# Displacement stage of a two-layer metaformer: POOL sums the channel tiles of x one image ahead, VectorE scales and turns the next image before the turns on the way back

### What is the reference?

```python
def _displace(x, off_int):        # each of 48 groups of 8 channels is shifted by its own (dx, dy)
    ...
def _L1_conv_ref(x, offset):
    off_round = jnp.round(offset)
    disp = _displace(x.reshape(B, P, cpp, h, w), off_round.astype(jnp.int32)).reshape(B, C, h, w)
    sub = offset - lax.stop_gradient(off_round)
    kernel = jnp.exp(-jnp.sum((field[None] + sub[:, None, None, :]) ** 2, axis=-1) / (2.0 * SIGMA ** 2))
    kernel = kernel / jnp.sum(kernel, axis=(1, 2), keepdims=True)       # 5 x 5 taps, separable
    return depthwise_conv(disp, kernel)
def _ln_c(v, eps=1e-6):           # over the channels
    m, s = jnp.mean(v, axis=1, keepdims=True), jnp.var(v, axis=1, keepdims=True)
    return (v - m) / jnp.sqrt(s + eps)
def _binarize_weights_groupwise(W):   # 5 groups of output rows: sign(W_g - mean(W_g))
    ...
x = x + _L1_conv_ref(_ln_c(x), L1_conv_offset)
t = _to_tokens(x)
t = t + _L1_ffn_ref(_ln_t(t), L1_ffn_W1, L1_ffn_b1, L1_ffn_W2, L1_ffn_b2)
```

### What was edited?

POOL adds the three channel tiles of each image of the displacement into one (`sum_tiles_d`), and TensorE takes the mean from this one tile. x gets a second buffer (`xd`) and is loaded one image earlier. rstd is written to `ph` in PSUM instead of SBUF, and scaling reads it there. VectorE's order becomes: turns to y of d, scaling and turning of d+1, turns back of d-1, centring of d+2. The weights' ten group sums are taken three or four at a time after the centring of iterations 1 to 3, in place of five at a time before the centring of iterations 1 and 2; the product for their totals moves from iteration 2 to 4; the ten signs go three or four at a time behind the copies of y in iterations 4 to 6, in place of five at a time in front of them in iterations 4 and 5. The first mean of image 1 stands behind the last down product instead of behind the ninth. Left out of the diff are the semaphores' declarations, and waits on their new counts for the first layer's weights and for the first up product.

```diff
@@ -964,7 +964,9 @@
 MAGIC = 1.5 * 2.0 ** 23
 NMAT = 2 * CT * PPG
 MOVED = tuple(range(FFN_B, B)) + tuple(range(FFN_B))
-SUM_IN, TOTAL_IN, SIGN_IN = (1, 2), 2, (4, 5)
+SUM_IN = ((), (0, 1, 2), (3, 4, 5), (6, 7, 8, 9), (), (), (), ())
+TOTAL_IN = 4
+SIGN_IN = ((), (), (), (), (0, 1, 2), (3, 4, 5, 6), (7, 8, 9), ())
 SETUP_STEPS = 19
 
 
@@ -1016,12 +1018,14 @@
         xh = (put("xh_0", [P, CT, HW], "shared", 0, F32R), put("xh_1", [P, CT, HW], "shared", 5 * TILE, F32R))
         xl = (put("xl_0", [P, CT, HW], "shared", 3 * TILE, F32R), put("xl_1", [P, CT, HW], "shared", 8 * TILE, F32R))
         xsum = (put("xsum_0", [P, HW], "shared", 6 * TILE), put("xsum_1", [P, HW], "shared", 4 * TILE))
+        xsum_d = (xsum[0], put("xsum_d", [P, HW], "shared", 19 * TILE // 2))
         gl = (put("gl_0", [P, AHEAD, HW], "shared", 7 * TILE, F32R), put("gl_1", [P, AHEAD, HW], "shared", 11 * TILE, F32R))
         gh = (put("gh_0", [P, AHEAD, HW], "shared", 11 * TILE, F32R), put("gh_1", [P, AHEAD, HW], "shared", 0, F32R))
         g = put("g", [P, 2, HW], "shared", 15 * TILE)
         mats = put("mats", [P, NMAT, P], "shared", 0)
         blocks = put("blocks", [P, NMAT, SIDE], "shared", NMAT * P * 4)
         work = put("work", [P, NMAT, SIDE], "shared", NMAT * (P + SIDE) * 4)
+        xd = (xn, put("xn_d", [P, CT, HW], "shared", NMAT * (P + 2 * SIDE) * 4))
         td = put("td", [P, CT, HW], "shared", 11 * TILE)
         te = put("te", [P, CT, HW], "shared", 14 * TILE)
         off_all = put("off_all", [P, NPOS * 2], "shared", 15 * TILE)
...
@@ -1119,13 +1124,17 @@
             def load_d(d):
                 if d == 0:
                     sp.wait_ge(split_lo, HALVES * FFN_B)
+                elif d == 1:
+                    sp.wait_ge(down_full, DOWNS - AHEAD + 1)
+                    nc.sync.sem_inc(top_seen, 1)
+                    sp.wait_ge(mean_d, HALVES)
                 else:
-                    sp.wait_ge(centered_d, HALVES * d)
+                    sp.wait_ge(centered_d, HALVES * (d - 1))
                 if B - FFN_B <= d < B:
                     sp.wait_ge(stored, 16 * (MOVED[d] + 1))
                 if d == B:
                     sp.wait_ge(stored_d, 16 * (B - FFN_B + 1))
-                sp.dma_start(xn[:], X[MOVED[d] if d < B else 0]).then_inc(x_in_d, 16)
+                sp.dma_start(xd[d % 2][:], X[MOVED[d] if d < B else 0]).then_inc(x_in_d[d % 2], 16)
 
             def finish_d(d):
                 sp.wait_ge(added_d, CT * (d + 1))
@@ -1158,18 +1167,20 @@
                     sp.wait_ge(up_full, UPS)
                     for q in range(GROUPS):
                         load_w1(1, q)
-                    load_d(1)
                 finish(f)
-            sp.wait_ge(down_full, DOWNS)
-            load_w2(1)
+            load_d(1)
             load_d(2)
             spread_top(LAST[0])
+            load_d(3)
             finish(LAST[0])
             sp.dma_start(xres[:], X[MOVED[0]]).then_inc(xres_in_d, 16)
             for d in range(B):
-                if d + 3 <= B:
-                    load_d(d + 3)
-                elif d + 3 == B + 1:
+                if d + 4 <= B:
+                    load_d(d + 4)
+                if d == 0:
+                    sp.wait_ge(down_full, DOWNS)
+                    load_w2(1)
+                if d + 3 == B + 1:
                     sp.wait_ge(centered_d, HALVES * (B + 1))
                     sp.wait_ge(stored_d, 16 * (B - FFN_B + 2))
                     sp.dma_start(xn[:], X[1]).then_inc(x_loaded, 16)
...
@@ -1296,24 +1307,23 @@
                             mean_of_d(0)
                         if f == LAST[0] and k == 4:
                             var_of_d(0)
-                        if f == LAST[0] and k == 8:
+                        if f == LAST[0] and k == MT - 1:
                             mean_of_d(1)
 
             def mean_of_d(d):
-                pe.wait_ge(x_in_d, 16 * (d + 1))
                 if d == 0:
                     pe.wait_ge(up_read, UPS)
                     pe.wait_ge(top_eps[0], FFN_B)
                 else:
-                    pe.wait_ge(ln_read_d, HALVES * d)
+                    pe.wait_ge(normed_d, HALVES * d)
                 if d == TOTAL_IN + 2:
-                    pe.wait_ge(summed, 2 * (GROUPS + 1))
+                    pe.wait_ge(summed, 4 * GROUPS)
                     mm(ph[0][:, 0:2 * GROUPS], ones[:], wsum[:].rearrange("p j q -> p (j q)"), start=True, stop=True).then_inc(sums_full, 1)
-                    pe.wait_ge(means_done, GROUPS + 3)
-                for h in range(HALVES):
-                    for t in range(CT):
-                        last = mm(ph[h][:], mean_w[:], xn[:, t, half(h)], start=t == 0, stop=t == CT - 1)
-                    last.then_inc(mean_d, 1)
+                pe.wait_ge(x_summed_d, d + 1)
+                for h in ((1, 0) if d == TOTAL_IN + 2 else range(HALVES)):
+                    if h == 0 and d == TOTAL_IN + 2:
+                        pe.wait_ge(means_done, GROUPS + 3)
+                    mm(ph[h][:], mean_w[:], xsum_d[d > 0][:, half(h)], start=True, stop=True).then_inc(mean_d, 1)
 
             def var_of_d(d):
                 for h in range(HALVES):
...
@@ -1409,7 +1419,7 @@
                 for h in range(HALVES):
                     act.wait_ge(var_full, HALVES * n + h + 1)
                     if f == FIRST[1] + 1:
-                        act.wait_ge(normed_d, HALVES * (B + 1))
+                        act.wait_ge(rstd_d, HALVES * (B + 1))
                     elif n > 0:
                         act.wait_ge(normed, HALVES * n)
                     af(rstd[:, half(h)], ph[h][:], ACT.Ln, bias=eps_t[:, 0:1]).then_inc(ln_read, 1)
@@ -1525,11 +1535,9 @@
                 act.wait_ge(means_done, q + 1 if layer == 0 else GROUPS + 3)
                 af(w1[:, :, group(HID, q)], raw1[:, :, group(HID, q)], ACT.Sign, bias=wmean[:, 0, q:q + 1]).then_inc(signed1, 1)
 
-            def sign2(layer):
+            def sign2(layer, q):
                 act.wait_ge(means_done, GROUPS + 1 if layer == 0 else GROUPS + 3)
-                for q in range(GROUPS):
-                    last = af(w2[:, :, group(DM, q)], raw2[:, :, group(DM, q)], ACT.Sign, bias=wmean[:, 1, q:q + 1])
-                last.then_inc(signed2, 1)
+                af(w2[:, :, group(DM, q)], raw2[:, :, group(DM, q)], ACT.Sign, bias=wmean[:, 1, q:q + 1]).then_inc(signed2, 1)
 
             def square_of_d(d, h):
                 act.wait_ge(centered_d, HALVES * d + h + 1)
@@ -1543,14 +1551,13 @@
                 for h in range(HALVES):
                     act.wait_ge(var_d, HALVES * d + h + 1)
                     if d > 0:
-                        act.wait_ge(normed_d, HALVES * d)
+                        act.wait_ge(rstd_d, HALVES * d)
                     else:
                         act.wait_ge(normed, HALVES * FFN_B)
                     af(rstd[:, half(h)], ph[h][:], ACT.Ln, bias=(eps_c if d < B else eps_t)[:, 0:1]).then_inc(ln_read_d, 1)
                 for h in range(HALVES):
                     act.wait_ge(ln_read_d, HALVES * d + h + 1)
-                    r = rstd[:, half(h)]
-                    af(r, r, ACT.Exp, scale=-0.5).then_inc(rstd_d, 1)
+                    af(ph[h][:], rstd[:, half(h)], ACT.Exp, scale=-0.5).then_inc(rstd_d, 1)
 
             def read_x(d, t):
                 for j in range(2):
...
@@ -1604,15 +1612,15 @@
                     if t < HALVES:
                         square_of_d(d + 1, t)
                 rstd_of_d(d + 1)
-                if d == SIGN_IN[0]:
-                    for q in range(GROUPS):
-                        sign1(1, q)
-                if d == SIGN_IN[1]:
-                    sign2(1)
                 for t in range(CT):
                     read_y(d, t)
                     if d == B - 1 and t < HALVES:
                         take_high(FIRST[1], t)
+                for j in SIGN_IN[d]:
+                    if j < GROUPS:
+                        sign1(1, j)
+                    else:
+                        sign2(1, j - GROUPS)
 
             for m in range(MT):
                 if m == MEAN_BEFORE:
...
@@ -1847,20 +1853,20 @@
                 last.then_inc(mats_done, 1)
 
             def center_of_d(d, h):
-                dve.wait_ge(x_in_d, 16 * (d + 1))
-                dve.wait_ge(mean_d, HALVES * d + h + 1)
+                dve.wait_ge(x_in_d[d % 2], 16 * (d // 2 + 1))
+                dve.wait_ge(mean_d, HALVES * d + (HALVES if d == TOTAL_IN + 2 else h + 1))
                 if d > 0:
                     dve.wait_ge(ta_done, CT * d)
                 else:
                     dve.wait_ge(gelu_done, MT * LAST[0] + CT)
-                v.tensor_tensor(xc[:, :, half(h)], xn[:, :, half(h)],
+                v.tensor_tensor(xc[:, :, half(h)], xd[d % 2][:, :, half(h)],
                                 ph[h][:].unsqueeze(1).broadcast_to([P, CT, T]), ALU.subtract).then_inc(centered_d, 1)
 
             def scale_of_d(d):
                 for h in range(HALVES):
```

(58 more changed lines are left out.)

### What did one profiled run look like?

How to read it: one execution, slowest core, us unless ns; L and a number is a source line. 1 busy time by engine, 2 the same in 40 slices (tenths; PEclk the granted TensorE clock), 3 DMA queues, 4 the chain that set the end, 5 groups by cost and what they waited for, 6 DMA issues and landing times. The chain is left out here.

```text
span 3851.7 us, 54128 instructions
## 1 busy us (share of the span) xinstructions
PE 3366.8 (87%) x16186; PEld 2323.2 (60%) x16186; DVE 3419.9 (89%) x3630; ACT 2522.6 (65%) x4515; POOL 2546.9 (66%) x2023
## 2 busy tenths in 40 slices
PE   6988989898988889798988989898779999789998
PEld 3565655565565566555555555666547776457776
DVE  3999999998999899899989999999957887786886
ACT  5867675776768577766857776686535555575553
POOL 3898897988898798889888897989901100351110
PEclk7999999998999999999999999999989999899999
DMA  3020220202021120202021120202030123451112
GB/s 134 10 102 18 86 86 19 86 18 90 14 102 36 69 85 18 87 18 94 18 95 38 65 87 17 86 18 94 1 107 33 50 73 127 176 200 50 62 39 84
DMA packets 81627, 259.13 MB, mean 67 GB/s; under 512 B 15213, under 2 KB 24045, under 8 KB 73093
## 3 DMA queue, kind: packets, MB, share of 16 engines
q1 hardware_dynamic: 80516, 254.04, 18.5%
q10 hardware_dynamic: 768, 1.05, 0.1%
HBM read 213.12 MB, written 41.95 MB: 66 GB/s over the span
## 5 line engine op out<-in xcount | busy, mean ns | idle before, releaser
L791 POOL TENSOR_TENSOR slot<-dtu,b_rep 128x512 f32<-128x512 f32 x1152 | 1453.7, 1276 | 283.9 <-PE ysum L386 282.8
L643 ACT ACTIVATE state<-dt,aneg 128x512 f32<-128x512 f32 x1152 | 780.6, 688 | 380.6 <-DVE slot L889 353.6
L386 PE MATMUL ysum<-ident,slot 128*128 128x128 f32 x6144 | 863.1, 285 | 147.2 <-DVE slot L889 122.8
L386 PEld LDWEIGHTS ysum<-ident,slot 128*128 128x128 f32 x6144 | 729.7, 147 | 409.0 <-issue 200.7
L801 POOL TENSOR_TENSOR slot<-slot,c_rep 128x512 f32<-128x512 f32 x576 | 734.4, 1275 | 66.8 <-ACT carry L652 43.3
L889 DVE TENSOR_TENSOR slot<-state,c_rep 128x512 f32<-128x512 f32 x960 | 641.1, 669 | 0.0
L471 PE MATMUL state<-diag_b,dtu_t 128*128 128x128 f32 x3072 | 452.6, 294 | 143.0 <-ACT carry L652 111.8
L471 PEld LDWEIGHTS state<-diag_b,dtu_t 128*128 128x128 f32 x3072 | 401.9, 204 | 175.1 <-ACT carry L652 117.9
L881 DVE TENSOR_TENSOR_SCAN state<-state,carry,slot 128x512 f32<-128x512 f32 x336 | 427.9, 1273 | 17.1 <-issue 9.0
L881 DVE TENSOR_TENSOR_SCAN state<-state,slot 128x512 f32<-128x512 f32 x336 | 408.3, 1215 | 12.3 <-ACT state L643 10.2
L881 DVE TENSOR_TENSOR_SCAN slot<-state,carry,slot 128x512 f32<-128x512 f32 x240 | 304.0, 1267 | 25.2 <-ACT slot L634 13.5
(11 more groups left out here) (229 smaller groups left out, 5982.3 us busy)
## 6 DMA issues: line engine op xcount, KB each, us to landing
c_rep<-rows_of_b_and_c SPq DMA_DIRECT2D x64, 1024.0 KB, 4.9
b_rep<-rows_of_b_and_c SPq DMA_DIRECT2D x64, 768.0 KB, 5.6
xres_l<-between_layers SPq DMA_DIRECT2D x18, 1536.0 KB, 10.1
xn_l<-between_layers SPq DMA_DIRECT2D x17, 1536.0 KB, 6.6
between_layers<-y SPq DMA_DIRECT2D x10, 1536.0 KB, 6.4
xn<-in_x SPq DMA_DIRECT2D x16, 768.0 KB, 4.5
xres<-in_x SPq DMA_DIRECT2D x16, 768.0 KB, 4.5
between_layers<-xres SPq DMA_DIRECT2D x16, 768.0 KB, 3.5
```

The lines of the kernel that those rows point to most:

```text
L386: last = mm(ysum[:, cols], slot[:, (NS * k + n) % SLOTS, cols], ident[:], start=first and j == 0, stop=final, is_transpose=True, skip_grou ...
L643: af(state[:, (NS * k + n) % BANKS], dt[:, k], ACT.Exp, scale=aneg[:, k, n:n + 1]).then_inc(exp_done, 1)
L791: tt(slot[:, q % SLOTS], dtu[:, k % 2], b_rep[:, b_row(n)], ALU.mult).then_inc(dbu_done, 1)
```

### How fast was the old version?

| | before |
| --- | --- |
| median of 3 runs | 3852.44 us |
| profiled run, its own time | 3853.51 us |
| span of the profile | 3851.7 us |
| mean granted TensorE clock | 0.951 |
| PE busy | 3366.8 us (87%) |
| DVE busy | 3419.9 us (89%) |
| ACT busy | 2522.6 us (65%) |
| POOL busy | 2546.9 us (66%) |

### What was predicted before the run?

VectorE was taken to set the displacement's pace, 24.4 us per image. Ring +6, signs +10, sums -10, TensorE's wait some -8, entry and exit 2 us each gained: near -6; clock about +5. Forecast 3,851 us, range 3,836 to 3,865.

### Did it help?

Change in run time: -0.15%.

The changed kernel takes 3846.89 us (median of 20 runs, 3841.99 to 3854.09) against 3852.60 us before (20 runs, 3848.90 to 3857.80). The ratio is 0.9985, with a 95% interval from 0.9978 to 0.9992: 5.7 us faster, clear of the noise and smaller than 0.2%.

A forecast was written before the change was run, and what follows sets the result against it.

The forecast's parts named there:

- The sums leave the path: Displacement: the ten group sums leave the path, -10 us, and TensorE's 13.8 us wait for them goes, some 8 us of it on the path.
- The ring through the turns back and ScalarE's copies: Displacement, one scaling to the next: 24.4 us with turns back behind scaling, 1 us more, +6 us over about six images.
- Scaling takes 3.4 us with rstd in PSUM: VectorE's scaling in the displacement: 3.4 us with one operand read from PSUM, where it took 6.9 us beside POOL's additions.
- The signs, hidden before, stand in the ring: ScalarE in the displacement: signs, 4.8 us for five and hidden until now, lengthen the path; ten cost about +10 us.
- Entry 2 us and exit 2 us faster: Displacement's start, one matmul pass over x instead of three behind the last down product: about 2 us gained; its end: 2 us.
- The low clock costs about 5 us: TensorE idles some 6 us between turning products and variance; the lowered clock costs up to 1.6 us an image, about +5 us.
- The predicted sum: Whole change, all effects in the displacement added: near -6 us before the low clock's about +5 us; forecast time 3,851 us.
- the clock term: TensorE's lowered granted clock after idling between turning products and variance in the displacement: about +5 us, most surely beside the signs.

### Why was the prediction right, and where its terms were not?

**The main cause.** The changed kernel is 5.7 us faster because the ten group sums of the weights, and the product for their totals, left the path. With only the sums and totals put back where they had stood, it took 3854.8 us, against 3846.9 with them moved and 3852.8 before: nothing of the gain was left, and the other parts of the change together made the kernel no faster (2.0 us slower, within the noise). In the two iterations where they had stood (1 and 2, counted from 0) the scalings lay 28.3 and 37.5 us apart before and 24.3 us after, 17.3 us less. The place of the sums and totals accounts for 9.2 us of this; the other 8.1 us stayed with them put back and belong to other parts of the change. Most of the 17.3 us was spent again in the same stage: iterations 3 to 6 are 13.1 us longer, because the turns back now stand behind the scaling. With the old order of the turns alone put back, the kernel took 3819.8 us, so the new order costs 27 us.

**Point by point.** The ring is here the chain of steps that leads from one scaling to the next, and a plain iteration is one that nothing else lengthens: 23.4 us before, 24.3 us after.

- *The sums leave the path, some 18 us (10 for the sums, 8 for TensorE's wait).* Right in size, and wrong in a part of its cause. Before, the two iterations were 19.0 us longer together than two plain ones; after, the sums cost nothing. But put back into the changed kernel, sums and totals made them only 1.6 and 7.6 us longer. In iteration 1 of the kernel before something else held the path, as three lines of its timeline show:

```profile
3292.82 5.15 DVE L1784 TENSOR_REDUCE wsum_l<-raw 128x1 f32<-128x921 f32 x5
3293.32 7.23 PE L1315 MATMUL ph_l<-xn_l,mean_w_l 128*128 128x512 f32 x12 [6.49 <-DMA xn_l<-between_layers]
...
3301.44 2.00 ACT L1562 ACTIVATE hid<-acc_l 128x256 f32<-128x256 f32 x4 [11.97 <-PE acc_l L1340]
```

  TensorE waited 6.49 us for the load of x until 3293.32, its twelve products for the mean then took 7.2 us, since they began at a granted clock of 0.50 (5.3 at full speed), and ScalarE's copies waited for the shifting products behind them, while the sums had ended at 3297.97. The change loads x earlier and needs four such products, which take 1.9 us. In iteration 2 the mean's products behind the totals took 7.3 us before and 3.8 with the sums put back. These shares are read from the traces; no run undoes the earlier load or POOL's sums of x alone.
- *The ring through the turns back and ScalarE's copies is 24.4 us, 1 us longer than the old one.* Right: 24.27 and 24.25 us against 23.4.
- *Scaling takes 3.4 us with rstd in PSUM.* Right, 3.42 us, but in the new order it says nothing: POOL's additions begin behind the scaling there. The test is the old order. With rstd in PSUM the scaling took 3.4 us wholly beside POOL's additions; with rstd in SBUF 6.9 us, and POOL's additions 11.6 us instead of 8.6. The two parts of the change cure the same trouble. The operand does it at no cost that ScalarE shows (it writes rstd in 1.11 us into PSUM and in 1.14 into SBUF), and the order adds a wait. In the old order the operand was worth 9.0 us (3828.8 against 3819.8). The Trainium skill's page "SBUF — State Buffer", section "Who interferes with whom", has this as a rule: VectorE with two SBUF inputs contends with a GpSimd instruction that reads SBUF, and with at most one SBUF input, outside the modes that use both of its ports, it does not. These runs agree, 6.9 against 3.4 us.
- *The signs, hidden before, stand in the ring, +10 us.* Right in kind, 8.8 us in size: the three iterations with signs took 26.91, 27.82 and 26.85 us against 24.26. With the signs in front of ScalarE's copies of y the kernel took 3840.3 us, 6.6 less.
- *Entry 2 us and exit 2 us faster.* Both mis-sized. From the scaling of image 0 to that of image 2 it was 54.6 us before and 53.8 after, so the entry gave 0.8: TensorE waited 7.1 us for POOL's first sum, and the products behind it ran at the low clock (3.75 us for four products that take 1.88 at full speed). From the last scaling to the second network's first centring it was 34.0 and 33.6 us, so the exit gave 0.4.
- *The low clock costs about 5 us, since TensorE idles between the products and the variance.* This step failed, in place and in size. TensorE idles in front of the 24 shifting products, because they write the banks out of which ScalarE still copies y; I had overlooked that wait. It lasts 4.7 us and the clock does fall, in each of iterations 1 to 6: the 24 products took 6.7 to 8.4 us against 5.34 at full speed. But ScalarE reads them only behind its copies of y, and that hides the loss in all iterations but one. In iteration 3 they took 8.38 us, the variance came late, and the iteration lasted 0.8 us more; with the four sums of that iteration taken away it was as long (25.03 against 25.09 us), so the sums aren't the cause. That the clock is the cause is read from the trace, not tested by a run.

The ledger by the intervals: -19.0 for the two iterations in which sums and totals had stood, -0.8 entry, -0.4 exit, +5.2 for six rings 0.87 us longer, +8.8 for signs, +0.8 for the clock, together -5.4 us, against 5.7 measured. The predicted sum was -6 before the clock term and -1 with it, and that term was mis-sized most: 0.8 us where 5 were put. That -6 lies so near the measured 5.7 is in part luck: entry and exit gave 2.8 us less than was put down, and the two iterations, the ring and the signs together came out 3.0 us better.

The ledger by the runs: the new order costs 27 us, and all the rest of the change gives 33 (3819.8 against 3852.8 us). With the old order and rstd in SBUF, both as before, the kernel took 3828.8 us, 24.0 less than before. These 24.0 us belong to the places of sums, totals and signs, to x summed by POOL with one pass for the mean, and to the second buffer of x with its earlier load. How they share them in the old order isn't tested.

TensorE's clock in the changed kernel around the 24 products of iteration 3 (columns: stretch, length, PE, PEld, DVE, ACT and POOL busy with their counts, granted clock, DMA share, GB/s):

```profile
3341.00:3342.00 1.00, 0.00 (x0) 0.00 (x0) 1.00 (x2) 1.00 (x2) 1.00 (x1) 1.00 0.00 0
3342.00:3343.00 1.00, 0.04 (x1) 0.07 (x1) 1.00 (x2) 1.00 (x2) 1.00 (x1) 0.56 0.00 0
3344.00:3346.00 2.00, 2.00 (x6) 1.63 (x5) 2.00 (x2) 2.00 (x3) 2.00 (x1) 0.50 0.00 0
3348.00:3350.00 2.00, 2.00 (x8) 1.68 (x8) 2.00 (x3) 2.00 (x4) 2.00 (x2) 0.76 0.00 0
```

TensorE had been idle since 3338.3. The granted clock fell from 1.00 to 0.50, from 2.4 to 1.2 GHz, shortly before its work began at 3342.96, and was back at full in the window from 3350. The Trainium skill's page "TensorE: Matmul & The Clock Gate", section "What's actually happening", says that the throttled state is the default and that activity releases it; the trace agrees, 0.50 behind idleness and 1.00 again under work.

### What carries over to other kernels?

When an engine's order is changed, follow the buffer that the later step frees: here a single buffer for the results tied ScalarE's copies to VectorE's turns back, and moving those turns by 6.9 us put 5.6 us of copies, and everything queued behind them, on the ring. What makes an iteration long is the wait that ends last there, and not the extra work that stands in it: the first five sums stood in an iteration 4.9 us longer than a plain one, and what ended last there was the load of x. Slack of one engine should be filled where it stands: the same signs cost 8.8 us behind the wait and hardly anything in front of it. And two cures for one trouble are to be tried one at a time, since the cheap one (an operand in PSUM) was hidden behind the price of the other.

### What was unexpected of the hardware?

- Contention between VectorE and POOL depends on when a load lands. With both operands in SBUF the same scaling took 3.38 us in three iterations and 6.9 in later ones, because the residual's load held POOL's additions back by 5.8 us and more in the former, as the trace reads. A load that is late for POOL made VectorE faster there, and the price of the SBUF operand was 9 us where 21 were expected.
- A fall of the granted clock to half cost next to nothing where the consumer of the products was late itself: six groups of products took 1.4 to 3.0 us longer than at full speed, and one iteration became 0.8 us longer.
